# Twenty constant products on a zeroed tile in front of the first transposes of a decoder layer

**Trace summary.** One profiled execution on the slowest core, in us unless ns is written; L12 is line 12 of the kernel. 1 busy time (PEld: TensorE's weight loads), 2 busy tenths in 40 slices (PEclk: granted clock), 3 DMA queues, 4 the chain that ended last, 5 costly groups with the idle time before them and its releaser, 6 DMA issues.

```text
span 128.2 us, 2760 instructions
## 1 busy us (share of the span) xinstructions
PE 119.8 (93%) x1041; PEld 97.8 (76%) x1041; DVE 107.8 (84%) x319; ACT 63.3 (49%) x185; POOL 38.3 (30%) x50
## 2 busy tenths in 40 slices
PE   0999999999787999999999999999999999999991
PEld 0888886798465678987898767888886888878890
DVE  0796866899975999999799999999986899995992
ACT  4748998955799537535924832054813450001000
POOL 8031523999981215332301006102231102000000
PEclk9999999999999999999999999999999999999999
DMA  3999995000000000000000001010001001010102
GB/s 98 335 380 297 274 360 172 0 0 5 5 0 0 0 5 0 5 0 0 5 0 0 0 0 46 3 41 5 3 0 41 0 0 41 5 43 0 41 0 82
DMA packets 8109, 7.34 MB, mean 57 GB/s; under 512 B 2312, under 2 KB 7968, under 8 KB 7968
## 3 DMA queue, kind: packets, MB, share of 16 engines
q1 hardware_dynamic: 7952, 7.11, 17.4%
q10 hardware_dynamic: 144, 0.07, 0.3%
HBM read 6.12 MB, written 1.05 MB: 56 GB/s over the span
## 4 chain that ended last, share of the span: by engine, by line
PE 71%; POOL 9%; DMA 6%; ACT 5%; DVE 3%; SPq 3%; issue 1%
PE low L1427 26%; PE high L1427 16%; DMA xin<-in_x 6%; POOL w_e_lo L396 5%; PE low L1484 4%; PE high L1440 3%; PE high L1501 3%; PE high L1547 3%; POOL rot_b L410 3%; PE high L1519 2%; PE high L1536 2%; DVE qk L889 2%; PE high L1529 2%; PE low L1477 2%; PE low L1501 1%; PE high L1492 1%
## 5 line engine op out<-in xcount | busy, mean ns | idle before, releaser
L1004 DVE SCALAR_TENSOR_TENSOR acc<-low,gate_x,acc 128x256 f32<-128x256 f32 x42 | 19.5, 479 | 2.2 <-PE low L1427 1.9
L901 DVE TENSOR_TENSOR probs<-low,dec 128x1024 f32<-128x1024 f32 x16 | 19.1, 1218 | 1.8 <-PE low L1484 1.6
L1427 PE MATMUL low<-w_e_hi,h3T_hi 128*128 128x512 f32 (+1 forms) x50 | 15.6, 394 | 0.0
L1427 PE MATMUL low<-w_e_lo,h3T_hi 128*128 128x512 f32 (+1 forms) x50 | 14.8, 376 | 0.0
L1427 PE MATMUL low<-w_e_hi,h3T_lo 128*128 128x512 f32 (+1 forms) x50 | 14.8, 376 | 0.0
L396 POOL TENSOR_TENSOR w_e_lo<-w_e,w_e_hi 128x512 fp32r<-128x512 f32 x8 | 11.0, 1404 | 4.4 <-ACT w_e_hi L520 4.4
L1427 PEld LDWEIGHTS low<-w_e_lo,h3T_hi 128*128 128x128 f32 x50 | 9.1, 188 | 1.9
L1427 PEld LDWEIGHTS low<-w_e_hi,h3T_lo 128*128 128x128 f32 x50 | 9.1, 188 | 1.9
L1484 PE MATMUL low<-qx,kT 32*128 32x256 f32 x128 | 9.2, 400 | 0.6 <-DVE qd L893 0.6
L392 POOL TENSOR_TENSOR x_rs<-x_ve,nhalf 128x2 f32<-128x2 f32 x4 | 2.8, 690 | 22.5 <-DVE x_ve L952 22.5
L1427 PEld LDWEIGHTS low<-w_e_hi,h3T_hi 128*128 128x128 f32 x50 | 8.3, 189 | 1.4 <-issue 0.5
(11 more groups left out here) (174 smaller groups left out, 293.2 us busy)
## 6 DMA issues: line engine op xcount, KB each, us to landing
w_e<-in_L_ffn_We SPq DMA_DIRECT2D x2, 1024.0 KB, 6.6
xin<-in_x SPq DMA_DIRECT2D x4, 256.0 KB, 4.8
dec<-in_decay SPq DMA_DIRECT2D x1, 1024.0 KB, 7.1
out<-acc SPq DMA_DIRECT2D x8, 128.0 KB, 1.7
w_qkv<-in_L_attn_Wq SPq DMA_DIRECT2D x1, 256.0 KB, 3.4
w_qkv<-in_L_attn_Wk SPq DMA_DIRECT2D x1, 256.0 KB, 3.7
w_qkv<-in_L_attn_Wv SPq DMA_DIRECT2D x1, 256.0 KB, 4.3
cin<-in_ctx SPq DMA_DIRECT2D x1, 256.0 KB, 7.7
```

The source lines that it names most:

```text
L901: ve.tensor_tensor(probs[:, t, i, :], low[:, 2 * i:2 * i + 2, :].rearrange("p a n -> p (a n)"), dec[:, i, :], ALU.mult).then_inc(s_scores_ ...
L1004: ve.scalar_tensor_tensor(out=acc[b % 2][:, t, :], in0=bank(n)[:, (e % 2) * D:(e % 2 + 1) * D], scalar=gate_x[b % 2][:, t, e:e + 1], in1=a ...
L1427: mm = pe.matmul(dst, a[:, c, a_cols], w[:, c, b_cols], start=(n == 0 and c == 0), stop=(n == 2 and c == KC - 1))
```

**Timings so far.**

| what | value |
|---|---|
| median of 3 runs (lowest, highest) | 130.19 us (130.19, 130.44) |
| the profiled execution's span | 128.2 us |
| TensorE matmul busy | 119.8 us (93%) |
| VectorE busy | 107.8 us (84%) |
| ScalarE, GpSimd busy | 63.3 us (49%), 38.3 us (30%) |
| granted TensorE clock, all 40 slices | 0.9 or more of full |

**Reference program.**

```python
x = x + _L0_attn_ref(_layernorm(x), Wq, Wk, Wv, Wo, rms_w)    # linear attention, 16 heads, rotary, decay, RMS norm
x = x + _L0_xattn_ref(_layernorm(x), ctx_512, W_k, b_k, ln_gamma, ln_beta)
x = x + _L0_ffn_ref(_layernorm(x), Wr, We, be)                # 8 experts, the top 2 of each row

q = _rotary((x @ Wq).reshape(B, T, H, D)); k = _rotary((x @ Wk).reshape(B, T, H, D))
v = (x @ Wv).reshape(B, T, H, D)
```

**Change tried.** VectorE first fills a new 128x128 float32 tile, `busy`, with zeros. `keep_clock` multiplies that tile with itself in place of the identity, at all of its calls. TensorE waits for the fill, issues twenty such products into bank 4, and only then waits for the identity; the three constant products that stood there are gone. The other calls, five behind the first transposes and two later, keep their counts.

```diff
+        busy = sb("busy", [P, P])
...
+        s_busy = sem("busy_filled")
...
+            ve.memset(busy[:], 0.0).then_inc(s_busy, 1)
             dve.wait_ge(s_x[0], 16)
             x0_centre()
...
             def keep_clock(k, n):
                 for _ in range(k):
-                    pe.matmul(bank(n)[:, 0:P], ident, ident, start=True, stop=True)
+                    pe.matmul(bank(n)[:, 0:P], busy[:], busy[:], start=True, stop=True)
...
+            pe.wait_ge(s_busy, 1)
+            keep_clock(20, 4)
             pe.wait_ge(s_ident, 16)
-            warm_up(2, 4)
-            keep_clock(1, 0)
             pe.wait_ge(s_x0_shift, 1)
             pe.wait_ge(s_x0_centre, 1)
             x_T(0, 4)
```

**Estimate beforehand.** It took the first 15 us as bound by the loads of x into VectorE, with TensorE nearly always busy afterwards; transposes 2.8 us late shrink to a lasting slip, 130.19 + 0.6 = 130.8 us, range 130.1 to 131.6.

**Outcome.**

| | before | after |
|---|---|---|
| median of 8 runs (lowest, highest) | 130.13 us (129.91, 131.23) | 131.31 us (130.30, 131.89) |
| profiled execution: its time, its span | | 131.89 us, 130.1 us |
| TensorE matmul busy | 119.8 us (93%) | 124.0 us (95%) |

What follows compares the result with a forecast made beforehand.

Steps and rivals of the forecast that it cites:

- The main cause: At batch 0's first transposes on TensorE: the twenty constant products make them start 2.8 us later than at 5.13.
- The slip stays to the end: From the transposes of q and k on, TensorE is nearly always busy; their 0.7 us slip should mostly stay.
- The moment of the full rate: In TensorE's opening constant products: full rate after 4 to 5.5 us of unbroken work, say at 5.4 us.
- the end of the queue: Twenty constant products ahead of batch 0's transposes: some 19 records until full rate, 21 at 0.12, ending near 7.9 us.
- the 0.4 us that the fast first QKV pair was to give back: First QKV product starts near 9.8 instead of 8.24, then saves 0.4 us, its first pair being at full rate.
- The slack: Between GpSimd's rotation and VectorE's sum at 14.54: 0.5 us absorbs part of the rotation's delay.
- The sum again: Whole kernel: 130.19 us before plus 0.6 us of slip gives 130.8 us.
- The way to the other side: Full rate by 4.5 us, twenty end by 7.4, slack swallows nearly all, batches 1 and 2 come earlier: 130.0 us.

**Why the prediction was right, and which term was off.**

**The main cause, shown.** TensorE works through its list in order. Twenty constant products of two records each took 6.5 to 7.7 us from 1.05 us on, while batch 0 had been centred at about 5.1 us. So batch 0's transposes began at 7.4 to 8.6 us instead of 5.13. The kernel took 131.31 us against 130.13. With eight or twelve products instead of twenty it took 130.02 and 130.01 us, as before; with forty 135.31 us. The zeroed tile, its fill and the early start are in all of these, so they cost nothing measurable.

Of the 3.4 us by which the transposes were late in the profiled execution, 1.9 us reached the end. Three things took the rest. The transposes, now at full rate, were 0.5 us shorter: ScalarE's high part of batch 0 began 0.64 us after them (8.56 to 9.20), before 1.16 us (5.13 to 6.29). Before, VectorE took up the low part 0.6 us after the high part had ended (6.88 to 7.50), as it was splitting the weights; after, at once (9.79 to 9.81). So the first QKV product was 2.3 us late. The last 0.5 us went at VectorE's sum of the rotation (below).

**The slip stays to the end: right.** The forecast said that what gets past the slack before the rotated q and k stays, as TensorE is nearly always busy from there. This is how the executions stand:

| kernel | transposes of q and k start, us | span, us | difference |
|---|---|---|---|
| eight products | 14.98 | 127.9 | 112.9 |
| before | 15.29 | 128.2 | 112.9 |
| twelve | 15.32 | 128.2 | 112.9 |
| none | 15.92 | 128.7 | 112.8 |
| twenty, three executions | 16.07, 16.69, 17.20 | 128.9, 129.5, 130.1 | 112.8, 112.8, 112.9 |
| forty | 20.55 | 133.4 | 112.9 |

Everything behind that point takes 112.8 to 112.9 us. That eight products stand 0.3 us ahead of the kernel before is no gain from TensorE: VectorE's sum of the rotation stands behind the statistics of batch 3 in its list, and these waited for the load of x until 13.46 us before and 13.49 us with twelve products, but with eight the load had landed when VectorE came to them, at 13.14 us.

**The moment of the full rate: the end of the queue came out close, partly by luck, and it is not one moment.** The forecast put the full rate at 5.4 us, after 4 to 5.5 us of work, though the one trace it had, of the kernel before, shows it 5.5 us after the first product. It took 0.234 us for a record at half rate and 0.12 at full. The first is 2.34 us over ten records, but those 2.34 us hold the last record's own length of 0.42 us; from start to start a record takes 0.213 us at half rate and 0.112 at full, and the first 0.375. With these, the 7.51 us from the first constant product (1.05) to the transposes (8.56) hold 27 more records at half rate, so the rate doubled at 7.2 us. By the same working it doubled at 6.2 and 4.9 us in the other two executions of twenty, at 4.4 us with twelve products and at 4.9 us with forty. That is 3.3 to 6.2 us after the first product. A moment too early and records too long nearly cancelled: the transposes were forecast for 7.9 us and started at 8.05 us in the execution nearest to the median time (131.33 us).

The Trainium skill, in "TensorE: Matmul & The Clock Gate", Part 1, says that the monitor behind this isn't started by the kernel, so that the transition shifts between runs, by 500 ns either way. The trace agrees that it shifts, but by more: the same kernel of twenty reached the full rate 3.8, 5.1 and 6.2 us after its first product. Why it shifts, no run here shows. Before, the chain of waits went through the loads of x, and the spread was smaller (seven of eight runs within 0.53 us, 25 more within 1.06 us). After, the moment lies on the path, and the runs go from 130.30 to 131.89 us.

**The term that was mis-sized: the 0.4 us that the fast first QKV pair was to give back.** The forecast had the first QKV product 1.56 us late and the second QK half, with the rotation behind it, only 1.2 us late. TensorE did run faster: before, its second QK half was through 3.22 us after the first product (8.24 to 11.46), and after the change in 2.91 us. But the rotation didn't get it. It moved by 2.39 us (12.33 to 14.72) for products that were 2.32 us late, and in the execution with the earliest full rate by 1.27 us for 1.19. The reason stands in ScalarE's and VectorE's own lists. Before (timeline; the rows are ScalarE's high part and VectorE's low part of batch 0, the centring of batch 2, TensorE's last product of the second QK half and the eviction of that half):

```profile
6.29 0.59 ACT L541 CAST xT_hi<-high 128x512 fp32r<-128x512 f32 x1 [0.18 <-PE high L1440]
...
7.50 0.69 DVE L877 TENSOR_TENSOR xT_lo<-high,xT_hi 128x512 fp32r<-128x512 f32 x1
...
10.85 0.91 ACT L552 ACTIVATE xc<-xin,nmean 128x256 f32<-128x256 f32 x2
...
10.99 0.63 PE L1427 MATMUL high<-w_qkv_lo,xT_hi 128*128 128x512 f32 x2
...
11.66 0.59 ACT L556 COPY qk<-high 128x512 f32<-128x512 f32 x1
```

After:

```profile
9.81 0.69 DVE L879 TENSOR_TENSOR xT_lo<-high,xT_hi 128x512 fp32r<-128x512 f32 x1 [1.93 <-ACT xT_hi L543]
...
12.07 0.75 DVE L856 BATCH_NORM_STATS2 stats<-xin 128x6 f32<-128x256 f32 x2
...
13.01 0.63 PE L1430 MATMUL high<-w_qkv_lo,xT_hi 128*128 128x512 f32 x2
...
13.27 0.91 ACT L554 ACTIVATE xc<-xin,nmean 128x256 f32<-128x256 f32 x2 [0.16 <-DVE nmean L864]
...
14.08 0.56 ACT L558 COPY qk<-high 128x512 f32<-128x512 f32 x1
```

VectorE's list has the statistics of batches 1 and 2 behind batch 0's low part, and ScalarE's has the centring of batch 2, which needs them, in front of the eviction of the second QK half. So that eviction follows the low part by 4.2 us before (7.50 to 11.66) and 4.3 us after (9.81 to 14.08). Before, TensorE's product and the centring were done at about the same time (11.62 us and just after); after, TensorE was done at 13.64 us and the eviction began only at 14.08. A slower TensorE does move it: with no product ahead it came 4.9 us after the low part (7.61 to 12.54), when TensorE was done with that half (12.50). With eight products TensorE was through with the second half at 11.27 us, 0.2 us earlier than before, and the rotation began at 12.42 us, no earlier than before. No kernel with that order changed was run, so this reading rests on the rows.

**The slack: right in size.** GpSimd's rotation ended at 14.03 us before and VectorE's sum began at 14.54. Of the 2.39 us, 1.92 came through (14.54 to 16.46), so 0.47 us was absorbed.

**The sum again.** With that one term put right and the others left as forecast (the first QKV product 1.56 us late, nothing back, 0.47 us absorbed), the sum is 1.1 us, against 1.18 us between the medians and 1.0 us (0.5 to 1.5) by the ratio. That it fits so well is partly luck. In the execution of 131.33 us the first QKV product was 1.81 us late (10.05), the rotation 1.89 us, and 0.48 us was absorbed, which gives 1.41 us; the span was 1.3 us longer. So the lateness of the first QKV product was 0.25 us too small as well, and the missing 0.4 us weighed more. The forecast was 0.6 us. Its time of 130.8 us was 0.5 us too low, within its range of 130.1 to 131.6.

**The way to the other side** was an early full rate, with the twenty products through by 7.4 us and a time of 130.0 us. In one execution the full rate came at 4.9 us and the transposes started at 7.42 us, and the kernel took 130.74 us. That is still 2.3 us after x is ready, more than the slack holds.

**What to carry to other kernels.**

Constant products that keep or raise TensorE's rate are safe when their list ends before the first real operand is ready, and that should hold at the slow rate, as the moment of the full rate varies: here eight products (sixteen records, 3.8 us) fitted, and twenty (6.5 to 7.7 us) did not. Twelve cost nothing either, but the traced execution had an early full rate; at half rate throughout they would have ended near 6.5 us, by an estimate from 0.213 us per record. Some of them did pay here (none at all cost 0.4%). What overruns the wait is first taken up by slack further on, and the rest is paid one to one: the three executions of twenty and that of forty differ in the end by what their transposes differ in the start (7.42, 8.05, 8.56 and 11.90 us; spans 128.9, 129.5, 130.1 and 133.4 us). When a faster stage is booked as a gain, look whether its consumer waits for that stage or stands behind other work in its own list.

**What the runs showed of the hardware.**

The time that TensorE needed to reach its full rate varied between executions from 3.3 to 6.2 us of nearly unbroken work, with identical instructions in three of them (3.8, 5.1 and 6.2 us). The profile's granted clock read 1.00 in the half-rate stretches too, so the rate was read from the spacing of the records' starts (0.213 against 0.112 us). Where a trace holds a record of the step to the full clock, it agrees (7.24 us in the profiled execution of twenty); the traces of twelve products and of the execution of 130.74 us hold none, though the pace doubled there too. By "TensorE: Matmul & The Clock Gate" in the Trainium skill, Part 1, the two levels are 1.2 and 2.4 GHz, and its caveat there is that the trace's clock events can't be fully trusted. The doubling of the pace agrees with the levels, and the flat 1.00 and the missing steps with the caveat.

Products of zeros raised the rate as well: it doubled in every one of these kernels, also where nothing but the zeroed tile had been multiplied (at 4.9 to 7.2 us with twenty products, at 4.4 us with twelve).
